# Attention and feed-forward layer on eight cores: another order at the second row pair, projections on two PSUM banks, DMA transposes from the fifth query tile, an activation block loaded ahead of the ring

**Profiler page.** The page is one execution under the profiler, slowest core; times in us unless marked ns, Lnnn a source line. Parts: engine busy times, 40 slices in busy tenths (PEclk is TensorE's granted clock), DMA queues, the critical chain, the costliest instruction groups (busy, mean ns, idle before and its releaser), DMA issues.

```text
span 1459.3 us, 26062 instructions; the slowest of 8 cores (1451.4 to 1459.3 us)
## 1 busy us (share of the span) xinstructions
PE 1420.3 (97%) x10536; PEld 967.7 (66%) x10536; DVE 691.2 (47%) x992; ACT 335.6 (23%) x439; POOL 196.8 (13%) x248
## 2 busy tenths in 40 slices
PE   6899999999989998999999999999999999999998
PEld 3454444456656666888845888845888845888843
DVE  5653243344434341566613566613566613566613
ACT  4662111221212120232201222201222201223201
POOL 2795000011221211000002000002000003000002
PEclk9999999999999999999999999999999999999999
DMA  5656886356698777655579655579655578655544
GB/s 178 183 214 158 220 205 171 97 138 146 181 208 182 198 206 263 224 150 150 168 234 273 204 157 146 163 241 280 198 155 149 164 237 281 199 152 153 149 141 144
DMA packets 109081, 272.12 MB, mean 186 GB/s; under 512 B 35681, under 2 KB 46177, under 8 KB 105634
## 3 DMA queue, kind: packets, MB, share of 16 engines
q1 hardware_dynamic: 89954, 187.60, 43.7%
q0 software_dynamic: 17280, 76.56, 19.2%
q10 hardware_dynamic: 1728, 6.29, 1.3%
HBM read 218.24 MB, written 64.49 MB: 194 GB/s over the span
## 4 chain that ended last, share of the span: by engine, by line
PE 84%; DMA 6%; issue 3%; DVE 3%; POOL 1%; ACT 1%; SPq 1%; DVEq 0%; ACTq 0%; POOLq 0%
PE ps L236 83%; DMA sx<-x 2%; DMA pb<-wprep 1%; DMA xs<-xs_scr 1%; DMA wqf<-wqkvT 1%; DMA pT_lo<-p_lo 1%; SPq L89 1%; DMA wvf<-wqkvT 1%; PE ps L354 1%; POOL s_sp L230 0%; SPq L94 0%; DVE xnT_lo L227 0%; DMA wst_scr<-tb 0%; DVE tb L227 0%; DVE fh L227 0%
## 5 line engine op out<-in xcount | busy, mean ns | idle before, releaser
L236 PE MATMUL ps<-xs,ring 128*128 128x256 f16 x5376 | 590.5, 273 | 4.7 <-DMA xs<-xs_scr 4.1
L236 PEld LDWEIGHTS ps<-xs,ring 128*128 128x128 f16 x5376 | 527.3, 98 | 68.2 <-issue 5.4
L236 PE MATMUL ps<-ring,hA_hi 128*128 128x512 f16 x672 | 254.7, 379 | 0.0
L236 PE MATMUL ps<-ring,hA_lo 128*128 128x512 f16 x672 | 254.7, 379 | 0.0
L236 PEld LDWEIGHTS ps<-ring,hA_lo 128*128 128x128 f16 x672 | 65.8, 98 | 78.9
L236 PEld LDWEIGHTS ps<-ring,hA_hi 128*128 128x128 f16 x672 | 65.8, 98 | 78.8
L236 PE MATMUL ps<-pT_hi,v_hi 128*128 128x128 f16 x544 | 93.5, 221 | 4.3 <-DMA pT_lo<-p_lo 4.3
L236 PE MATMUL ps<-xnT_hi,wqh 128*128 128x512 f16 x256 | 97.0, 379 | 0.4 <-DVE wql L233 0.4
L236 PE MATMUL ps<-xnT_hi,wql 128*128 128x512 f16 x256 | 97.0, 379 | 0.0
L236 PE MATMUL ps<-xnT_lo,wqh 128*128 128x512 f16 x256 | 97.0, 379 | 0.0
L227 DVE TENSOR_TENSOR hA_lo<-fh,hA_hi 128x1536 f16<-128x1536 f32 (+1 forms) x48 | 95.1, 2016 | 1.8 <-ACT hA_hi L222 1.8
(11 more groups left out here) (119 smaller groups left out, 1580.0 us busy)
## 6 DMA issues: line engine op xcount, KB each, us to landing
ring<-wst_scr SPq DMA_DIRECT2D x252, 512.0 KB, 3.6
pb<-wprep POOLq DMA_DIRECT2D x18, 1024.0 KB, 10.1
xs<-xs_scr POOLq DMA_DIRECT2D x7, 1792.0 KB, 13.7
wst_scr<-tb POOLq DMA_DIRECT2D x44, 256.0 KB, 4.1
wst_scr<-pb POOLq DMA_DIRECT2D x33, 256.0 KB, 3.1
xs_scr<-s_sp SPq DMA_DIRECT2D x16, 512.0 KB, 5.8
sscr<-stl SPq DMA_DIRECT2D x16, 512.0 KB, 4.3
sx<-sscr POOLq DMA_DIRECT2D x32, 256.0 KB, 5.9
```

Of the source, the lines that this page charges most:

```text
L236: return k.op("te", lambda e: e.matmul(out, lhsT, rhs, start=start, stop=stop, skip_group_check=shared), inc=inc)
```

**Timings so far.**

| | us |
|---|---|
| median of 3 runs | 1463.65 (1463.21 to 1464.1) |
| profiled execution | 1460.85 |
| span of its slowest core | 1459.3 |
| TensorE (PE) busy in the span | 1420.3 (97%) |
| VectorE (DVE) busy | 691.2 (47%) |
| ScalarE (ACT) busy | 335.6 (23%) |
| GpSimd (POOL) busy | 196.8 (13%) |

**Reference program.**

```python
# per core: x [2048, 1024] float32
xn = layernorm(x)
q, k, v = split(xn @ w_qkv.T, 3)             # 512 columns each
attn = softmax(causal(q @ k.T) / sqrt(512))  # 2048 x 2048
s = (attn @ v) @ w_out.T + b_out
h = silu(xn @ (wg / 127).T) * (xn @ (wu / 127).T)   # integer weights, 3072 hidden
g = silu(h @ (wd / 127).T)
out = x + s * g
```

**Modification.** The loop body for z = 1 is written out in another order. Projection half 0 stays on bank 7 and half 1 goes to bank 5, the TensorE transposes keep bank 4 alone, `FLIP` goes from 8 to 4, q and k weight loads from the third on are issued by ScalarE's queue, and the second block of xs is issued ahead of the first six ring loads.

```diff
     def wq_load(mi):
+        eng = "sy" if mi < 2 else "se"
         if mi >= 2:
-            k.wait("sy", wsplit[mi - 2])
-        wq_tok[mi] = k.dma("sy", wqf[:, mi % 2], ...)
+            k.wait("se", wsplit[mi - 2])
+        wq_tok[mi] = k.dma(eng, wqf[:, mi % 2], ...)
...
     ln_factors(1, 1)
-    ln_apply(1, 1)
-    x_load(3, 1)
     k.wait("gp", wv_ok[3])
     sums(0)
...
     vt = [v_part(0, 2, (2, 3)), None]
-    for z in range(1, NP + 1):
+    turn_rows(1, 0)
+    vt[1] = v_part(8, 3, (2, 3))
+    evac_act(1, 0)
+    ln_apply(1, 1)
+    turn_rows(1, 1)
+    x_load(3, 1)
+    ln_stats(2, 0)
+    evac_ve(1, 0)
+    ln_factors(2, 0)
+    v_evac(0, 0, 2, vt[0])
+    ln_stats(2, 1)
+    evac_act(1, 1)
+    evac_ve(1, 1)
+    ln_apply(2, 0)
+    x_load(4, 0)
+    ln_factors(2, 1)
+    v_evac(0, 1, 3, vt[1])
+    ln_apply(2, 1)
+    x_load(4, 1)
+    keep_odd(1)
+    sums(1)
+    sums_split(0)
+    for h in range(2):
+        ln_stats(3, h)
+        ln_factors(3, h)
+    wq_load(0)
+    wq_load(1)
+
+    for z in range(2, NP + 1):
...
-    FLIP = 8
+    FLIP = 4
...
-    def turn(i, g, ready):
-        b = 4 + g % 2
+    def turn(i, ready):
         (all transposes of tile i into bank 4, one evacuation)
...
     def project(i, n2):
+        ob = (7, 5)[n2]
-        k.wait("te", oa_ok[i], *out_free)
+        k.wait("te", oa_ok[i], *out_free[ob])
...
-        t = mm_group(bank(7), terms)
+        t = mm_group(bank(ob), terms)
...
         if i == NT - 2:
+            k.wait("sy", p_ready[NT - 1], k.tok("dZ0"), k.tok("dZ1"))
+            xs_tok.append(k.dma("sy", xs[:, 1], xs_d.ap()[1], "dXT"))
             for n in range(RING_A):
                 ring_load(n)
-            k.wait("sy", p_ready[NT - 1], k.tok("dZ0"), k.tok("dZ1"))
-            xs_tok.append(k.dma("sy", xs[:, 1], xs_d.ap()[1], "dXT"))
```

More of the change, by code:

```diff
@@ L267, in wq_load @@
     def wq_load(mi):
+        eng = "sy" if mi < 2 else "se"
         if mi >= 2:
-            k.wait("sy", wsplit[mi - 2])
-        wq_tok[mi] = k.dma("sy", wqf[:, mi % 2], wq_r[:, :, mi * 128:(mi + 1) * 128], f"dWq{mi % 2}")
+            k.wait("se", wsplit[mi - 2])
+        wq_tok[mi] = k.dma(eng, wqf[:, mi % 2], wq_r[:, :, mi * 128:(mi + 1) * 128], f"dWq{mi % 2}")
     x_load(0, 0)
@@ L487, in build_program @@
             b = 2 * (z % 2) + h
[L488 to L491, removed]
+            t = v_part(z - 1 + 8 * h, b, range(4))
             if not last:
                 turn_rows(z, h)
-            v_evac(z - 1, h, b, vt[h])
+            v_evac(z - 1, h, b, t)
             if not last:
@@ L498, in build_program @@
             if z + 1 < NP:
-                if z == 1:
-                    ln_stats(2, h)
-                    ln_factors(2, h)
                 ln_apply(z + 1, h)
@@ L513, in build_program @@
                 ln_factors(z + 2, h)
-        if z == 1:
-            wq_load(0)
-            wq_load(1)
         if z == NP - 2:
@@ L693, in build_program @@
     pe_qkv = k.tok("pe")
-    tr_free.update({4: bank_free[4], 5: bank_free[5]})
+    tr_free = {4: bank_free[4]}
     av_free = bank_free[6]
-    out_free = bank_free[7]
+    out_free = {7: bank_free[7], 5: bank_free[5]}
     k.wait("gp", k.tok("dZ0"), k.tok("dZ1"), pe_qkv)
@@ L717, in ring_load @@
         ring_tok[n] = k.dma("sy", ring[n % RING], wst_d.ap()[:, 2 * gi:2 * gi + 2], f"rg{n % RING}")
-    def turn(i, g, ready):
-        b = 4 + g % 2
[L722 to L726, removed]
+    def turn(i, ready):
+        k.wait("te", se_exp[i], *tr_free[4])
+        for j in range(i + 1):
+            o = bank(4)[:, j * 128:(j + 1) * 128]
             i_ = pfull[:, j * 128:(j + 1) * 128]
-            t = k.op("te", lambda e, o=o, i_=i_: e.transpose(o, i_, ident), inc=(j4 == jmax - 1))
+            t = k.op("te", lambda e, o=o, i_=i_: e.transpose(o, i_, ident), inc=(j == i))
         ptr_done[i] = t
-        src = bank(b).rearrange("p (c n) -> p c n", c=4)[:, 0:jmax]
-        gs = slice(g * 4, g * 4 + jmax)
+        src = bank(4).rearrange("p (c n) -> p c n", c=4)[:, 0:i + 1]
         k.wait("se", t)
@@ L734, in turn @@
             k.wait("se", wo_lo[1])
-        hi, lo = pT[i % 2]
-        t2 = copy("se", hi[:, gs], src, scale=SP)
+        hi, lo = (x[:, 0:i + 1] for x in pT[i % 2])
+        t2 = copy("se", hi, src, scale=SP)
         k.wait("ve", t2)
-        done = stt(lo[:, gs], src, SP, hi[:, gs], ALU.mult, ALU.subtract)
-        tr_free[b] = (done,)
+        done = stt(lo, src, SP, hi, ALU.mult, ALU.subtract)
+        tr_free[4] = (done,)
         ready.append(done)
@@ L754, in values @@
         nonlocal av_free
-        k.wait("te", *av_free, p_ready[i])
+        k.wait("te", *av_free, *ready, p_ready[i])
         for j in range(i + 1):
-            if i < FLIP and j % 4 == 0:
-                k.wait("te", ready[j // 4])
             for m in range(KQ):
@@ L775, in project @@
     def project(i, n2):
-        nonlocal out_free
         cols = slice(n2 * 512, (n2 + 1) * 512)
         oa = oaT[i % 2]
-        k.wait("te", oa_ok[i], *out_free)
+        ob = (7, 5)[n2]
+        k.wait("te", oa_ok[i], *out_free[ob])
         terms = []
@@ L782, in project @@
             terms += three([oa[0][:, kc], oa[1][:, kc]], [wo[0][kc][:, cols], wo[1][kc][:, cols]])
-        t = mm_group(bank(7), terms)
+        t = mm_group(bank(ob), terms)
         k.wait("ve", t, inv_ok[i], stl_sent[i % 2], wo_lo[KQ - 1])
-        t = stt(stl[i % 2][:, cols], bank(7), invr[i % 2], b_bc[:, cols], ALU.mult, ALU.add)
-        out_free = (t,)
+        t = stt(stl[i % 2][:, cols], bank(ob), invr[i % 2], b_bc[:, cols], ALU.mult, ALU.add)
+        out_free[ob] = (t,)
         if n2 == 1:
@@ L798, in build_program @@
         ready = []
-        ngr = (i + 4) // 4
         if i < FLIP:
-            for g in range(ngr):
-                turn(i, g, ready)
-        else:
+            turn(i, ready)
+        if i >= 8:
             project(i - 1, 0)
-        if i == 0:
-            wo_split(3)
         iv, rs = invr[i % 2], rsum[i % 2]
@@ L818, in build_program @@
             sc_mask(i + 2)
-        if 0 < i < FLIP:
+        if i == 0:
+            wo_split(3)
+        if 0 < i < 8:
             project(i - 1, 0)
@@ L841, in build_program @@
     free = {0: sc_free[0][0], 1: sc_free[1][0], 2: sc_free[2][0], 3: sc_free[3][0], 4: tr_free[4][0],
-            5: tr_free[5][0], 6: av_free[0], 7: out_free[0]}
+            5: out_free[5][0], 6: av_free[0], 7: out_free[7][0]}
     se_att = k.tok("se")
```

**Effect.** Faster: a run takes 1.1% less time than it did.

| | before | changed |
|---|---|---|
| device time, us | median 1463.45 (1462.87 to 1464.1) | 1446.6 and 1448.92 |
| ratio of the times | 1 | 0.9893 (95%: 0.9871 to 0.9914) |
| profiled: cores without a wait of 2 us or more for pT_lo, span in us | 1451.4 to 1452.1 | 1435.2 to 1436.4 |
| profiled: cores with such a wait | 1455.9 to 1459.3 | 1443.7 to 1446.8 |

The ratio makes 1447.8 us of 1463.45, 15.7 us less. In some executions some cores run at a lower granted clock for a time, as cores 2 and 3 did in the profiled one of the changed kernel (0.76 to 0.85 by stretches of 20 us, from about 50 to 210 us), and such executions are left out of the times and ratios, and those two cores out of the rows.

The account below looks back on a forecast made before the run. TensorE was taken to bound the kernel where the change acts; -6 - 1.8 - 3.5 - 4.1 - 2.9 + 2 = -16.3 gave 1447.4, and with a little given back by new queue waits 1448 us, range 1441 to 1456.

Parts of the forecast that it names:

- The activation block, 4.1 us: Start of the feed-forward stage: the block no longer queues behind six ring loads, so its 4.1 us wait goes.
- The two banks, 3.5 us: Second projection starts before the first is read: about 3.5 of 3.9 us in five waits for stl go.
- The second row pair, 6 us and 1.8 us for the clock: Kernel start: evacuations first cut about 6 of 7.5 us of TensorE waits; 1.8 us of lost clock behind them returns.
- 26 transposes, 2.9 us: From tile 4 on, DMA transposes replace 26 TensorE transposes, five of which take 0.55 us: 2.9 us go.
- The latency of the DMA transposes, 2 us at tiles 5 to 7: Single buffers make the DMA transposes of tiles 5, 6 and 7 follow one another: 2 us charged as a loss.
- The rival: Tiles 4 to 7 wait 4 us each for DMA transposes, the clock drops, gains vanish: near 1467 us; slower given 0.03.
- The wait at tile 9, "stays": TensorE's 4.3 us wait at tile 9 was to stay, as that tile's softmax still follows its scores.

**Why the prediction was right, and where its steps were off.**

The prediction was 1448 us, and 1447.8 was measured. That its sum of 16.3 us less came so close is luck: the new order of the second row pair was forecast about 5 us too high, and against that stand about as many us that the sum didn't have, the clock at the start of the feed-forward stage (some 2 us), a shorter wait in the first softmax (1.45 us) and a charge of 2 us for the latency of the DMA transposes that no core paid.

- **Main cause.** The feed-forward stage begins at the later of two arrivals: TensorE's end of attention, and the transfers that bring its inputs. Both are counted here from the first VectorE operation of the last weight unit, whose stores the first weight loads wait for. Before, on core 0, TensorE arrives after 23.9 us and the transfers after 28.7, because the second activation block (xs) was issued behind those weight loads. With the block ahead, the transfers take 21.3 us; with two PSUM banks for the projections, TensorE takes 20.3. The stage so starts after 21.3 us instead of 28.7, 7.3 us of the 16.7 that core 0 gained. With only the block moved the kernel took 0.9956 of the time before, with a distance of 23.8; with everything changed except that move it took 0.9984, with an interval that holds 1, and the distance was 29.0. TensorE then only waits longer for the block, 8.7 to 10.3 us instead of 4.1 to 6.3, with a half clock behind as before. Not all of the rest is lost in that wait: two cores of that run that had no long wait for DMA-transposed probabilities were 4 to 7 us shorter than before, and the cores that set the metric lost this again, with waits of up to 8.8 us for these.
- **The activation block, 4.1 us.** The wait is of that size (4.7 us on core 0), but 1.1 us of it come back as a wait for a weight slot. The prediction took the place in the queue behind six loads as the cost; what counted was that the queue stood still until stores landed, 13 us later than the block is issued now (531.86 against 545.18).
- **The clock behind that wait was left out.** Before, the granted clock was 0.83 in the 10 us from 565 to 575 us on core 0, 1.7 us of time; after, 1.00 from 550 to 560. That is most of the 2.07 us by which core 0's feed-forward stage got shorter, with the same work in it.
- **The two banks, 3.5 us.** Right in size: all 3.9 us that TensorE waited for VectorE to read a projection (stl) are gone. 3.2 us of them stand behind the start of the last unit's preparation, so they pay only together with the moved block. With one bank alone put back the distance was 23.8 us instead of 21.3.
- **The second row pair, 6 us and 1.8 us for the clock.** This step failed. Of the waits for the low halves of the transposed rows only the two short ones (1.45 and 1.20 us) went, and 0.20 us for ScalarE (a_od), 2.9 us in all. The 3.2 us wait, which the prediction named as the one that goes, only moved, from 47.85 to 44.58 us, and the clock over the 20 us around it is 0.91 in both kernels. With the old order put back these waits rose from some 5 to 7.5 to 8.0 us. Up to the transposes of query tile 2, 3.95 us were gained instead of 7.8. 1.45 us of that come from a wait for the probabilities (pfull) in the first softmax (2.13 to 0.68), which is as short with the old order put back; that run and the changed kernel both issue the last split of the output weights later, a piece of the change that the prediction passed over and no run tried alone. 0.76 us went to a new wait there, for the low half of the attention output (oaT_lo). The move of weight loads for q and k to ScalarE's queue was tried by no run alone either.
- **26 transposes, 2.9 us.** Right: with them put back the last unit was 3.3 us later, 0.7 of it for stl. But on three of four cores without a long wait 1.2 us is swallowed again at the start of the feed-forward stage, where the transfers now arrive last. Cores without a long wait gained about 1.5 us.
- **The latency of the DMA transposes, 2 us at tiles 5 to 7.** No core waited there: these transposes take 1.3 to 3.6 us of queue time each, against 5.68 for the first of tile 9 before. The rival, waits of 4 us at tiles 4 to 7 and a time near 1467, fell with that.
- **The wait at tile 9, "stays".** The prediction took 4.3 us of one core for a constant. In the profiled executions it is 0 to 4.3 us before and 0 to 9.3 us in the changed kernel, with up to 3.4 us lost to a half clock behind it. It comes with the difference between a core at 1435 us and the one at 1447 us that sets the metric. With the transposes of tiles 4 to 7 back on TensorE four cores still waited 3.5 to 7.1 us there, so these alone don't cause it, though three of these waits were about half as long as in the changed kernel. What does stays open. Holding back one unit's transfers during that transpose took the wait at tile 9 away, but there were waits at other tiles and the kernel was slower than the changed one, 0.9957 of before.

**What to carry to other kernels.**

Where a new stage begins, write down both arrivals, that of the engine and that of its data, counted from the last operation they share: a saving counts only on the one that is later. On the metric the moved load alone gave 6.4 us here, the rest alone 2.3, and both 15.7, though part of that difference lies in waits whose cause is open. A load whose own condition is met early belongs ahead of the loads in its queue that wait for a store: here it was 1792 KB, and the stores beside it took 4 us longer to land, yet with this move alone the stage began 23.8 us after the last unit's first operation instead of 28.7. And when a wait stands in a chain of engines, don't expect a reordering to remove the longest one because it removes its neighbours; read which operation it follows in the new order.

**What the runs showed of the hardware that was not expected.**

In the profiled executions of the kernel before, the changed one, and the ones with only the activation block moved or with the transposes of tiles 4 to 7 put back, the waits of 2 us and more for pT_lo, which DMA transposes, fall on exactly one core of each pair 0 and 1, 2 and 3, 4 and 5, 6 and 7: cores 1, 3, 4, 7 in the first, 1, 2, 5, 6 in the second, 0, 3, 5, 6 in the third, 0, 3, 5, 7 in the fourth. In the four other kernels the pairs don't divide so cleanly: in each, both cores of at least one pair wait. The Trainium skill, "HBM Reference", section "Specifications (TRN2)", says that the two cores of a pair share the bandwidth of their memory. That would fit one core being held up while its neighbour passes, but no run here ran a core without its neighbour, and the cause isn't shown.

The clock fell to half behind the wait of 3.2 us, near 48 us in the kernel before and near 45 us in the changed one, and behind shorter ones: with the transposes of tiles 4 to 7 put back, core 7 waited 2.28 us for a weight slot at the start of the feed-forward stage, and the clock was 0.77 in 5 us behind that (us, then PE, PEld, DVE, ACT, POOL busy, granted clock, DMA share, GB/s):

```profile
565.00:570.00 5.00, 5.00 (x37) 4.03 (x36) 0.69 (x1) 0.60 (x1) 0.00 (x0) 0.77 0.93 283
```

The length of the wait alone doesn't decide it: with the old order of the second row pair, core 6 waited 2.33 us at the same place and the clock stayed at 1.00. Waits of 1 us for stl left it at 1.00 too.
